# The stage ahead of the first scores, spread over more engines

## The diff under test

The first four tiles of x come in four transfers with a semaphore each. The cast of the positions goes from VectorE to ScalarE. For the first half of x, VectorE normalises two tiles and ScalarE two, by scale and shift, for which the inverse root makes the shift in two more operations. For the second half GpSimd makes the inverse root and ScalarE normalises all four tiles. GpSimd makes its one-hots before the low part of the rotary table, and the one-hots have eight buffers. On ScalarE one weight split goes ahead of the first copies of the tables.

```diff
+        one_hot += [probs_hi[:, :], probs_lo[:, :]] + [o[:, :, :].rearrange("p j t -> p (j t)") for o in (o_hi, o_lo)]
...
-            return engine.tensor_scalar(one_hot[n % len(one_hot)], pos_f[:, half(n // PC)],
+            return engine.tensor_scalar(one_hot[n], pos_f[:, half(n // PC)],
...
# SyncE
-            sp.dma_start(acc[:, halves[0], :], x[:, halves[0], :]).then_inc(x_loaded[0], 16)
+            for b in range(TPH):
+                sp.dma_start(acc[:, b, :], x[:, b, :]).then_inc(x_first[b], 16)
...
# TensorE
             for b in range(TPH):
-                pe.wait_ge(normed_ready, b + 1)
+                if b < 2:
+                    pe.wait_ge(first_by_dve, b + 1)
+                else:
+                    pe.wait_ge(first_by_act, b - 1)
                 turn_tile(normed(b), TPH + b)
...
-                pe.wait_ge(normed_ready, TPH + b + 1)
+                pe.wait_ge(first_by_act, b + 3)
                 turn_tile(normed(TPH + b), 3 * TPH + b)
...
# ScalarE
+            def normalise_first(b):
+
+                nc.scalar.activation(normed(b), acc[:, b, :], ACT.Identity, bias=var_eps[:, b:b + 1],
+                                     scale=rstd[:, b:b + 1]).then_inc(first_by_act, 1)
+
+            act.wait_ge(pos_loaded, 32)
+            nc.scalar.copy(pos_f, pos_i).then_inc(pos_cast, 1)
             act.wait_ge(rope_loaded, 16)
             nc.scalar.copy(tab_hi, rope_tab).then_inc(tab_hi_done, 1)
+            act.wait_ge(rstd_first, 1)
+            for b in (2, 3):
+                normalise_first(b)
...
             split_qkv(1, 0)
+            split_qkv(2, 0)
             cos_sin(0)
-            for i in range(2, NW - 1):
+            for i in range(3, NW - 1):
                 split_qkv(i, 0)
...
                 nc.scalar.copy(staging[i], turn_bank(n)[:, :]).then_inc(staged, 1)
+            act.wait_ge(rstd_ready, 1)
+            for b in range(TPH, B):
+                normalise_first(b)
...
# GpSimd
+            pool.wait_ge(pos_cast, 1)
+            for n in range(HOTS_POOL):
+                hot(nc.gpsimd, n).then_inc(pool_hot_ready, 1)
             pool.wait_ge(tab_hi_done, 1)
             low(tab_lo, rope_tab, tab_hi).then_inc(tab_split, 1)
-
-            pool.wait_ge(cast_done, 1)
-            for n in range(HOTS_POOL):
-                hot(nc.gpsimd, n).then_inc(pool_hot_ready, 1)
             for i in range(3):
                 split_qkv(i, 0)
             rotate(NP0, -1)
             for i in range(3, 5):
                 split_qkv(i, 0)
             rotate(PROLOGUE_Q[0], -1)
+            pool.wait_ge(stats_ready, 2 * B)
+            invert_std(nc.gpsimd, link, slice(TPH, B), rstd_ready, True)
             split_qkv(5, 0)
...
# VectorE
-            dve.wait_ge(x_loaded[0], 16)
             for b in range(TPH):
+                dve.wait_ge(x_first[b], 16)
                 tile_stats(b, b)
-            dve.wait_ge(pos_loaded, 32)
-            nc.vector.tensor_copy(pos_f, pos_i).then_inc(cast_done, 1)
             dve.wait_ge(stats_ready, 2 * TPH)
-            invert_std(nc.vector, link, slice(0, TPH))
-            normalise(range(TPH), 1)
-            dve.wait_ge(cast_done, 1)
+            invert_std(nc.vector, link, slice(0, TPH), rstd_first, True)
+            dve.wait_ge(rstd_first, 1)
+            for b in range(2):
+                nc.vector.tensor_scalar(normed(b), acc[:, b, :], mean_var[:, b, 0:1], rstd[:, b:b + 1],
+                                        ALU.subtract, ALU.mult).then_inc(first_by_dve, 1)
+            dve.wait_ge(pos_cast, 1)
...
-            dve.wait_ge(hot_used, PC)
             for n in range(PC, 2 * PC):
                 hot(nc.vector, n).then_inc(hot_ready, 1)
...
             for b in range(TPH, B):
                 tile_stats(b, b)
-            project_out(PROLOGUE_Q[0], -1)
-            dve.wait_ge(stats_ready, 2 * B)
-            invert_std(nc.vector, link, slice(TPH, B))
-            for n in PROLOGUE_Q[1:]:
+            for n in PROLOGUE_Q:
                 project_out(n, -1)
-            normalise(range(TPH, B), 2)
             project_out(PROLOGUE_V[0], -1)
```

More of the change, by code:

```diff
@@ L275, in build @@
         ties = r3.rearrange("p b (i k) -> p b i k", i=RG)
-        x_loaded = [sem(f"x_loaded{h}") for h in range(2)]
+        x_first = [sem(f"x_first{b}") for b in range(TPH)]
+        x_second = sem("x_second")
         ctx_loaded = [sem(f"ctx_loaded{h}") for h in range(2)]
@@ L286, in build @@
         wo_loaded = sem("wo_loaded")
-        cast_done = sem("cast_done")
+        pos_cast = sem("pos_cast")
+        cap_done = sem("cap_done")
+        rstd_first = sem("rstd_first")
+        rstd_last = sem("rstd_last")
+        first_by_dve = sem("first_by_dve")
+        first_by_act = sem("first_by_act")
         chain = sem("chain")
@@ L429, in out_bank, with invert_std @@
             return bank[(2, 3, 5, 7, 0, 1, 6, 2)[b]]
-        def invert_std(engine, link, cols, shift=False):
+        def invert_std(engine, link, cols, done, shift=False):
             y, v, m, t = rstd[:, cols], var_eps[:, cols], minus_half[:, cols], tmp8[:, cols]
@@ L451, in invert_std @@
                 ins = engine.tensor_scalar(v, t, -1.0, None, ALU.mult)
-            ins.then_inc(rstd_ready, 1)
+            ins.then_inc(done, 1)
         def hot(engine, n):
-            return engine.tensor_scalar(one_hot[n % len(one_hot)], pos_f[:, half(n // PC)],
+            return engine.tensor_scalar(one_hot[n], pos_f[:, half(n // PC)],
                                         iota_t[:, n % PC:n % PC + 1], None, ALU.is_equal)
@@ L480, in _ @@
             sp.dma_start(mask_i, mask).then_inc(mask_loaded, 16)
-            sp.dma_start(acc[:, halves[1], :], x[:, halves[1], :]).then_inc(x_loaded[1], 16)
+            sp.dma_start(acc[:, halves[1], :], x[:, halves[1], :]).then_inc(x_second, 16)
             sp.dma_start(ctx_raw2[:], ctx_in[:, halves[1], :]).then_inc(ctx_loaded[1], 16)
@@ L518, in _ @@
                 else:
-                    sp.wait_ge(normed_ready, B + b - TPH + 1)
+                    sp.wait_ge(normed_ready, b - TPH + 1)
                 if b == 0:
@@ L783, in cos_sin @@
                         pe.wait_ge(hot_ready, n + 1 - HOTS_POOL)
-                    pe.matmul(bank[2 + h][:, :], tab_lo[:, c, :], one_hot[n % 4], start=(c == 0), stop=False)
-                    pe.matmul(bank[2 + h][:, :], tab_hi[:, c, :], one_hot[n % 4],
+                    pe.matmul(bank[2 + h][:, :], tab_lo[:, c, :], one_hot[n], start=(c == 0), stop=False)
+                    pe.matmul(bank[2 + h][:, :], tab_hi[:, c, :], one_hot[n],
                               start=False, stop=(c == PC - 1)).then_inc(hot_used, 1)
@@ L818, in _ @@
             for b in range(TPH, TPH + 2):
-                pe.wait_ge(normed_ready, B + b - TPH + 1)
+                pe.wait_ge(normed_ready, b - TPH + 1)
                 turn_tile(normed(b), 2 * B + b)
@@ L978, in attend @@
                     if last and s in (NORM_STEP, NORM_STEP + 1):
-                        act.wait_ge(rstd_ready, 3)
+                        act.wait_ge(rstd_ready, 2)
                         for b in range((s - NORM_STEP) * 2, (s - NORM_STEP) * 2 + 2):
@@ L1037, in _ @@
                 if i == 2:
-                    act.wait_ge(cast_done, 1)
+                    act.wait_ge(pos_cast, 1)
                 nc.scalar.copy(staging[i], turn_bank(n)[:, :]).then_inc(staged, 1)
+            act.wait_ge(rstd_ready, 1)
+            for b in range(TPH, B):
+                normalise_first(b)
             for b in range(TPH):
@@ L1135, in attend @@
                         pool.wait_ge(stats_ready, 2 * (B + TPH))
-                        invert_std(nc.gpsimd, link, slice(0, TPH), True)
+                        invert_std(nc.gpsimd, link, slice(0, TPH), rstd_ready, True)
                     if last and s in (7, 8):
@@ L1140, in attend @@
                         pool.wait_ge(stats_ready, 2 * (B + 6))
-                        invert_std(nc.gpsimd, link, slice(TPH, TPH + 2))
+                        invert_std(nc.gpsimd, link, slice(TPH, TPH + 2), rstd_ready)
             def expert_w(e):
@@ L1210, in _ @@
             pool.wait_ge(stats_ready, 2 * (B + 7))
-            invert_std(nc.gpsimd, link, slice(6, 7))
+            invert_std(nc.gpsimd, link, slice(6, 7), rstd_ready)
             ramp(firsts, [[-1, NE]], base=NE).then_inc(order_ready, 1)
@@ L1255, in tile_stats, with normalise @@
                 nc.vector.bn_aggr(mean_var[:, b, :], stats[:, b, :]).then_inc(stats_ready, 1)
-            def normalise(tiles, n):
-                dve.wait_ge(rstd_ready, n)
+            def normalise(tiles, done, n):
+                dve.wait_ge(done, n)
                 for b in tiles:
@@ L1302, in invert_tile @@
                         link(ins)
-                ins.then_inc(rstd_ready, 1)
+                ins.then_inc(rstd_last, 1)
             def attend(g, last):
@@ L1312, in attend @@
                                                 ALU.subtract).then_inc(rw_split, 1)
```

(22 more changed lines are left out.)

## What the kernel has to compute

```python
x = x + xattn(layernorm(x), ctx, ctx, pos, mask, Wq, Wk, Wv, Wo)      # 32 heads, 8 key heads, 128 wide
x = x + ffn(layernorm(x), ...)                                        # 16 experts, 2 chosen, and a shared one

def layernorm(x, eps=1e-05):
    return (x - mean(x)) / sqrt(var(x) + eps)

# in xattn
cos, sin = cos_t[position_ids], sin_t[position_ids]                   # tables of 512 positions
q = q * cos + rotate_half(q) * sin
k = k * cos + rotate_half(k) * sin
scores = q @ k.T / sqrt(128)
```

## Baseline

| | |
|---|---|
| time, median of 3 runs | 840.37 us (839.91 to 841.75) |
| the profiled execution: time, span | 841.05 us, 839.2 us |
| TensorE (PE) busy | 764.9 us, 91% |
| VectorE (DVE) busy | 580.0 us, 69% |
| ScalarE (ACT) busy | 314.2 us, 37% |
| GpSimd (POOL) busy | 308.9 us, 37% |
| chain that ended last | PE 73%, DVE 17%, issue 3%, ACT 3%, POOL 2%, DMA 2% |

### One profiled run, no edit

How to read it: one execution, slowest core, us unless ns; L and a number is a source line. 1 busy time by engine, 2 the same in 40 slices (tenths; PEclk the granted TensorE clock), 3 DMA queues, 4 the chain that set the end, 5 groups by cost and what they waited for, 6 DMA issues and landing times.

```text
span 839.2 us, 11299 instructions
## 1 busy us (share of the span) xinstructions
PE 764.9 (91%) x3783; PEld 624.7 (74%) x3783; DVE 580.0 (69%) x981; ACT 314.2 (37%) x896; POOL 308.9 (37%) x311
## 2 busy tenths in 40 slices
PE   2888999999999999999999999999978977999990
PEld 2767887888788788878878887887756865676650
DVE  6879887886987788698778869877857671221115
ACT  2634433442443344244334424433453303334330
POOL 3563234231533523253253325324136121555540
PEclk9999999999999999999999999999989997999995
DMA  8211011001102100110210001010004762844438
GB/s 341 86 43 48 1 76 51 2 18 58 50 0 75 50 0 27 48 50 0 75 50 0 37 38 50 0 52 26 1 0 172 260 221 93 288 139 145 145 113 312
DMA packets 23493, 68.00 MB, mean 81 GB/s; under 512 B 5236, under 2 KB 5364, under 8 KB 21032
## 3 DMA queue, kind: packets, MB, share of 16 engines
q1 hardware_dynamic: 18504, 51.37, 16.9%
q0 software_dynamic: 4960, 16.26, 6.0%
HBM read 53.19 MB, written 14.42 MB: 81 GB/s over the span
## 4 chain that ended last, share of the span: by engine, by line
PE 73%; DVE 17%; issue 3%; ACT 3%; POOL 2%; DMA 2%; DVEq 0%; SPq 0%; POOLq 0%; ACTq 0%
PE bank_ps L548 17%; PE bank_ps L550 17%; PE bank_ps L549 17%; PE bank_ps L684 7%; PE bank_ps L733 4%; PE bank_ps L700 3%; PE bank_ps L741 3%; DVE sb_probs L1337 2%; ACT sb_probs L989 2%; PE bank_ps L668 2%; DVE sb_rope_b L1290 2%; DVE sb_rope_b L1289 2%; DVE sb_rope_a L1288 2%; DVE sb_capped L1316 1%; PE bank_ps L681 1%
## 5 line engine op out<-in xcount | busy, mean ns | idle before, releaser
L989 ACT ACTIVATE sb_probs<-sb_capped,sb_neg_max 128x128 f32<-128x128 f32 x256 | 99.8, 391 | 88.8 <-DVE sb_neg_max L1321 88.7
L1116 POOL TENSOR_TENSOR sb_q_t<-sb_rope_a,sb_rope_b 128x512 f32<-128x512 f32 x64 | 82.3, 1285 | 121.6 <-DVE sb_rope_b L1290 121.6
L548 PE MATMUL bank_ps<-sb_act_hi,sb_wq_lo 128*128 128x512 f32 x288 | 117.2, 407 | 5.7 <-DVE sb_rope_b L1290 5.4
L550 PE MATMUL bank_ps<-sb_act_hi,sb_wq_hi 128*128 128x512 f32 x288 | 113.2, 393 | 0.0
L549 PE MATMUL bank_ps<-sb_act_lo,sb_wq_hi 128*128 128x512 f32 x288 | 113.0, 392 | 0.0
L548 PE MATMUL bank_ps<-sb_wo_hi,sb_o_lo 128*128 128x512 f32 x256 | 102.1, 399 | 1.8 <-DVE sb_o_lo L1349 1.7
L550 PE MATMUL bank_ps<-sb_wo_hi,sb_o_hi 128*128 128x512 f32 x256 | 100.3, 392 | 0.0
L549 PE MATMUL bank_ps<-sb_wo_lo,sb_o_hi 128*128 128x512 f32 x256 | 100.2, 391 | 0.0
L1083 POOL TENSOR_TENSOR sb_wq_lo<-sb_wq_raw,sb_wq_hi 128x512 fp32r<-128x512 f32 x36 | 46.3, 1289 | 110.6 <-ACT sb_wq_hi L898 102.8
L997 ACT CAST sb_o_hi<-bank_ps 128x512 fp32r<-128x512 f32 x64 | 37.5, 586 | 117.7 <-PE bank_ps L550 117.7
L977 ACT CAST sb_probs_hi<-bank_ps 128x512 fp32r<-128x512 f32 x64 | 37.6, 587 | 96.2 <-PE bank_ps L741 96.1
(11 more groups left out here) (217 smaller groups left out, 1575.0 us busy)
## 6 DMA issues: line engine op xcount, KB each, us to landing
sb_wq_raw<-wq SPq DMA_DIRECT2D x8, 1024.0 KB, 4.8
sb_wo_raw<-wo SPq DMA_DIRECT2D x8, 1024.0 KB, 4.8
sb_w_all<-w SPq DMA_DIRECT2D x16, 512.0 KB, 4.9
sb_wkv_raw<-wkv SPq DMA_DIRECT2D x8, 512.0 KB, 5.6
sb_w_all<-w SPq DMA_DIRECT2D x16, 256.0 KB, 6.3
xn_d<-sb_q_t SPq DMA_DIRECT2D x16, 256.0 KB
sb_w_all<-y_d SPq DMA_DIRECT2D x8, 512.0 KB, 6.9
sb_acc<-x SPq DMA_DIRECT2D x2, 1024.0 KB, 9.1
```

The costliest lines, as they stand in the source:

```text
L548: pe.matmul(out_ap, st_lo, mv_hi, start=first, stop=False)
L550: return pe.matmul(out_ap, st_hi, mv_hi, start=False, stop=last)
L989: ins = nc.scalar.activation(probs[:, s % 2, j, :], capped[:, s % 2, j, :], ACT.Exp, bias=neg_max[:, s % 2, j:j + 1], scale=1.0, accum_out ...
L1116: nc.gpsimd.tensor_tensor(dst, rope_a[:, part, :], rope_b[:, part, :], ALU.add).then_inc(roped, 1)
```

## Expected

TensorE is busy 91% of the span, but before the first scores VectorE sets the order, GpSimd behind it. The sum 3.5 + 9.2 - 4.9 = 7.8 us off 840.4 gave 832.6 us, between 829.0 and 836.5.

## On the chip

The edit saved 0.85% of the run time.

The changed kernel took 833.95 us (median of 4 runs, 833.34 to 836.16) beside 841.01 us of the kernel before: 7.06 us less, a ratio of 0.9915 with a 95% interval from 0.9894 to 0.9936, which is 5.4 to 8.9 us. The profiled execution of the changed kernel is the slowest of its four: 836.16 us, with a span of 834.3 us; the other three spans are 831.5 to 832.5 us.

The account below looks back on a forecast made before the run.

Parts of the forecast that it names:

- First half of x: Prologue before the first Q: earlier inverse root and normalisations shared with ScalarE close TensorE's transpose gap, worth about 3.5 us.
- Second half of x: Prologue up to the first scores: VectorE loses 9.2 us of work, GpSimd's root costs 4.9 us; GpSimd releases scores at 47 us.
- The split of the 9.2 us: VectorE's second-half work: inverse root from 36.01 to about 41.25 us, plus four normalisations of 3.92 us in all.
- The forecast's way to a slower kernel: Prologue: one-hots stretch VectorE's first root, GpSimd's queue delays the last rotation beyond 55 us; about 842.5 us, slower 0.04.
- the early statistics: First half of x: four transfers let statistics start before the whole megabyte is in; with the cast moved, root some 3 us earlier.
- Everything after the first scores moves unchanged: After the first scores, at 55.43 us before: all later work was expected to move with them unchanged.
- Eight one-hot buffers: One-hots in the prologue: the added buffers only take away a wait that is short here; no size given.

## Looking back

### Why the prediction was right

The main cause of the measured 7.06 us is that work which VectorE did piece after piece ahead of the first scores now runs on ScalarE and GpSimd, so that the first scores start 7.88 us earlier, at 47.55 instead of 55.43 us; everything ahead of them is prologue, and TensorE is the bottleneck behind them. The forecast was 7.8 us, from 840.4 to 832.6 us, with the first scores at 47 us. The path was right and the sum came out well, though several of its terms came out otherwise.

- **First half of x, forecast 3.5 us.** TensorE's transposes of the first half end at 18.43 instead of 22.02 us, 3.6 us earlier, and the first Q, which is the mark between the two halves, is rotated on GpSimd at 32.50 instead of 35.85 us, 3.35 us earlier. With this half of the change alone the kernel is 3.98 us ahead at the end of the attention's weight splits (548.26 against 552.24 us), and its time is 0.9975 of before (0.9954 to 0.9997). The size was right, two of its steps were not, and that they cancelled is luck. The inverse root was to begin some 3 us earlier and began 2.1 us earlier (8.40 against 10.50), since the fourth tile of x was read only at 7.45 us. And the first block of transposes was taken to wait for the context as before, while the context came 1.45 us later behind the three added issues; the 32 transposes in one piece made that good, 5.92 us against two times 3.65 us. The later ones ran faster (15 in the 1.7 us from 16.5 us on, against 10 in the 2 us from 12.5); the rows give a granted clock of 1.00 throughout, so why is not shown.
- **Second half of x, forecast 9.2 less 4.9, so 4.3 us.** From the rotation of the first Q to the first scores it took 19.58 us before and 15.05 us after, 4.5 us less. VectorE lost the root and the four normalisations, and GpSimd's queue, with the root of 4.87 us (33.88 to 38.75) in it, became the path in their place. With this half alone the first scores came at 50.97 us, 4.46 us earlier, and the time is 0.9959 of before (0.9937 to 0.9981). With the root put back on VectorE, the first scores came 3.35 us later than in the changed kernel; with one Newton step less on GpSimd they came 1.34 us earlier, 1.09 us of it behind the first Q. So GpSimd's queue does release the first scores, as forecast. The split of the 9.2 us is not borne out. By the forecast the root's move is worth 5.3 less 4.9 us, so about 0.4, and the normalisations 3.9. With the root left on VectorE, the normalisations on ScalarE brought 1.77 us at the first scores, 1.15 us of it TensorE's clock, and nothing at the end of the attention's weight splits; moving the root as well brought 3.35 and 4.22 us at these two marks. The root on VectorE took 5.81 us and held back the projections behind it. That the two terms add up to the right size is in part luck.
- **The halves add up.** At the end of the attention's weight splits they are worth 3.98 and 4.31 us, and together 8.08 us; at the first scores 2.76 and 4.46, and together 7.88.
- **The forecast's way to a slower kernel.** It said that GpSimd's one-hots would overlap VectorE's first inverse root and stretch it. In the changed kernel the root is nearly done when they begin (10.07 us; one operation of 0.58 us, one of 0.28), and that is where the four transfers pay: with x in one transfer the root took 5.25 instead of 3.28 us and the first scores came 2.62 us later, and with the one-hots also held until the root was done they came at 47.72 us again. The forecast counted the early statistics as a gain of their own; the runs show that they pay by keeping VectorE's root clear of GpSimd. 2.6 us hung on it, and with that overlap the kernel was still faster than before (836.56 us, one run, beside 842.16).
- **"Everything after the first scores moves unchanged".** The medians fall short of the forecast by 0.7 us, which lies within the interval of 5.4 to 8.9 us, so they do not show it wrong. Through the seven groups it held: the lead was 8.18 us at the first weight load after the first scores' group (113.02 against 104.84 us) and 8.08 us at the last. In the profiled execution 3.2 us of it is lost: 1.85 us at the first expert tiles, where TensorE's clock came back one tile later, and 1.2 us behind the last scatter (817.58 and 811.47 us), in the loads and stores at the end. The other three spans, 831.5 to 832.5 us, are 6.7 to 7.7 us under the 839.2 us of before.
- **Eight one-hot buffers** were called a wait too short to matter. In the trace of the kernel before, VectorE waits 1.41 us for its buffers at 24.78 us. They were not tried alone, so what that wait is worth is not shown.

### What to carry to other kernels

When work moves from a busy engine to an idle one in a prologue, count what it costs on the new engine's queue and look at what stands behind it there: here 9 us left VectorE and 4.9 us came back by GpSimd. A chain of many small VectorE operations should run while GpSimd is quiet (2.75 us then, 5.25 us beside GpSimd's work); a wait of one line did that as well as four transfers (first scores at 47.72 against 47.55 us). In a kernel bound by TensorE, time saved ahead of its steady stretch can arrive nearly whole at the end: here 7.06 of 7.88 us, with an interval of 5.4 to 8.9.

### What the runs showed of the hardware

TensorE's clock after a pause came back at different points of the same work. The windows of the kernel before around its first two expert tiles (us from the start; length, busy time and count of each engine, granted clock, share and GB/s of DMA):

```profile
698.00:702.00 4.00, 4.00 (x11) 3.04 (x11) 0.00 (x0) 0.04 (x1) 0.59 (x1) 0.50 0.26 66
703.70:705.80 2.10, 2.10 (x11) 1.79 (x11) 0.00 (x0) 0.01 (x1) 0.00 (x0) 1.00 0.34 127
```

and those of the changed kernel around its first three:

```profile
690.00:693.80 3.80, 3.80 (x10) 2.81 (x10) 0.00 (x0) 0.00 (x0) 0.62 (x1) 0.50 0.23 69
696.00:699.50 3.50, 3.50 (x10) 2.76 (x10) 0.00 (x0) 0.00 (x0) 0.00 (x0) 0.52 0.03 12
701.70:703.50 1.80, 1.80 (x9) 1.58 (x9) 0.68 (x1) 0.96 (x2) 1.37 (x2) 1.00 0.08 30
```

In both kernels the first tile's products ran at 1.2 GHz (0.50), after TensorE had idled 6.8 us before and 6.4 us in the changed kernel. The second tile's products ran at the full 2.4 GHz before (1.00), and in the changed kernel still at 1.2 GHz (0.52), the third's at the full clock. From the fifth gather to the first scatter it took 10.30 us before and 12.15 us in this execution, 1.85 us more. With the second half of the change alone it took 12.18 us, and the second tile's products were at 0.50 there too. In the kernels with one transfer, with the one-hots held and with two Newton steps, which have that half as well, it took 10.30, 10.30 and 10.28 us, and with the first half alone and with the second root on VectorE 9.65 and 9.73 us. So the change does not always bring it; what decides it stays open, with one trace of each kernel. The Trainium skill says, in "TensorE: Matmul & The Clock Gate", Part 1, that where the clock rises varies from run to run. The traces agree that it varies: the granted clock was back at 1.00 by 703.1 us before, 7.3 us after the first tile's first transpose, and by 699.5 us in the changed kernel, 11.7 us after it.

The other surprise is how unevenly GpSimd slows VectorE. Under GpSimd's two-input operations on 512 columns a VectorE operation on 4 columns took 1.16 to 1.29 us, about as long as the operation beside it (1.26 to 1.30 us); under its one-hots most took 0.16 us and a few 0.28 to 0.73.
